# First attention of a two-layer kernel: query halves share PV's columns and the output projection's rows, V is made for two heads in one call, and Q and Y take turns in the score banks

## The diff under test

- PV: the two column halves of MISC take the two query halves, where they took even and odd key blocks. PV of an item is one chain of eight steps. It starts when the item is transposed whole, so the transposed tiles get a third buffer.
- Output projection: it takes 64 rows for each query half and writes the bank pair 2 and 3, where it took 128 rows (the sum of even and odd blocks) and wrote MISC twice. One normalisation of 512 columns and one addition of 1024 stand for two of 512 each.
- V: one call has the columns of two heads (128) and four key blocks, where a call had 64 columns and four key blocks; an item has one call, where it had two.
- Q of the next item is projected as a whole into the bank pair 0 and 1, where it was two calls into MISC. Its high and low part are one instruction each on ScalarE and VectorE.
- Q and Y take each one place of the score ring in an item, so 16 scores and two guests go round three pairs. `ring(v)` gives the pair.
- The copy of the biases (`bcur`) is gone, and the loads of weights and the broadcasts of the reciprocals are set in new places.

```diff
+            (r16(16384, 4096).bitcast(F32), r16(20480, 4096).bitcast(F32)))]
...
+        def ring(v):
+            at = v + (1 if v >= 1 else 0) + (1 if v >= 5 else 0)
+            return 2 * (at % 3)
+
+        Y_PAIR, Q_PAIR = 2, 0
...
@@ ScalarE @@
+                    if s in (1, 2) and nxt:
+                        high_k(n + 1, s - 1)
                     if later:
+                        keep_t(m, (s + 5) % 8, 0)
                     if own:
+                        exponent(n, s, 0)
+                    if s == 2 and nxt:
+                        high_q(n + 1)
...
@@ VectorE @@
+            def low_q(m):
+                dve.wait_ge(s_qhi_ok, m + 1)
+                V.scalar_tensor_tensor(out=QT[m % 2][:, 1, :], in0=PS[:, Q_PAIR:Q_PAIR + 2, :].rearrange("p a b -> p (a b)"),
...
+                    if s == 7 and prv:
+                        normalise(n - 1)
+                    if s == 0 and 1 <= n <= last0 - 2:
+                        keep_v(n + 1)
                     if own:
+                        maximum(n, s, 0)
                     if own if s else prv:
+                        weigh(n if s else n - 1, (n if s else n - 1) % 2, (s + 7) % 8)
+                    if s == 0 and n >= 2:
+                        add_out(n - 2)
+                    if s in (1, 2) and nxt:
+                        low_k(n + 1, s - 1)
                     if own:
+                        maximum(n, s, 1)
+                    if s == 2 and nxt:
+                        low_q(n + 1)
...
@@ TensorE @@
+            def scores(n, s, p):
...
+                if v == 0:
+                    pe.wait_ge(s_klo_ok, 2 * (n + 1))
+                    pe.wait_ge(s_qlo_ok, n + 1)
+                    pe.wait_ge(s_qx_dma, 32 * (n + 1))
+                if v == 3 and n >= 2:
+                    pe.wait_ge(s_y_ok, n - 1)
+                elif v == 7 and n + 1 < last0:
+                    pe.wait_ge(s_qlo_ok, n + 2)
+                elif v in (1, 2, 5, 6):
+                    at_least(pe, s_exp, u - 1)
+                else:
+                    at_least(pe, s_exp, u - 2)
...
+                vt = v_slot(h // 2, b, j // 4)[:, j % 4, 64 * (h % 2):64 * (h % 2) + 64]
+                for half in range(2):
+                    mm = MM(MISC[64 * half:64 * half + 64, :], vt, PT[(2 * n + half) % 3][j // 4][:, j % 4, :],
+                            start=(j == 0), stop=(j == 7))
...
+                for half in range(2):
+                    r = slice(64 * half, 64 * half + 64)
+                    mm = MM(PS[:, Y_PAIR + half, :], wo_s[r, :], on[r, :], start=True, stop=True)
...
+                if part == 1:
+                    pe.wait_ge(s_klo_ok, 2 * m + 1)
...
+                for j in range(4):
+                    at = b * T + (4 * i + j) * 128
+                    mm = MM(MISC[:, j * 128:j * 128 + 128], xT[:, at:at + 128], wv_s[:, :, :].rearrange("p h d -> p (h d)"),
+                            start=True, stop=True)
...
+                for s in range(8):
                     if own:
+                        scores(n, s, 0)
+                    if s == 0 and n >= 2:
+                        to_out(n - 2)
+                    if s == 2 and nxt:
+                        project_q(n + 1)
+                    if 3 <= s < 7 and prv:
+                        values(n - 1, 2 * s - 6)
                     if later:
+                        turn(m, (s + 5) % 8, 0)
                     if own:
+                        scores(n, s, 1)
                     if later:
+                        turn(m, (s + 5) % 8, 1)
+                    if s in (0, 1) and nxt:
+                        project_k(n + 1, s)
+                    if 3 <= s < 7 and prv:
+                        values(n - 1, 2 * s - 5)
+                    if s == 7 and 0 <= n <= last0 - 3:
+                        project_v(n + 2)
```

More of the change, by code:

```diff
@@ L177, in two_layers @@
         s_y_ok = sem("s_y_ok")
[L178 to L181, removed]
+        s_khi_ok = sem("s_khi_ok")
+        s_klo_ok = sem("s_klo_ok")
+        s_qx_dma = sem("s_qx_dma")
+        s_q_mm = sem("s_q_mm")
+        s_k0_mm = sem("s_k0_mm")
+        s_qhi_ok = sem("s_qhi_ok")
+        s_qlo_ok = sem("s_qlo_ok")
         s_v_mm = sem("s_v_mm")
@@ L184, in two_layers @@
         s_row_dma = sem("s_row_dma")
-        s_rb_dma = [sem(f"s_rb_dma{i}") for i in range(2)]
+        s_rb_dma = [[sem(f"s_rb_dma{i}{j}") for j in range(2)] for i in range(2)]
         s_yt_mm = sem("s_yt_mm")
@@ L283, in two_layers, with v_slot @@
         last0 = 2 * H0
[L285 to L299, removed]
+        def v_slot(p, b, i):
+            return VS[(0, 4)[p % 2] if (b, i) == (0, 0) else 2 * b + i]
+        def ring(v):
+            at = v + (1 if v >= 1 else 0) + (1 if v >= 5 else 0)
+            return 2 * (at % 3)
+        Y_PAIR, Q_PAIR = 2, 0
         def at_least(eng, done, count):
@@ L390, in swap_q @@
[L390 to L403, removed]
-                if own:
[L405 to L419, removed]
@@ L421, in _, with spread_r @@
-            heads(sp, item)
+            def spread_r(n, half):
+                sp.wait_ge(s_rr_ok, 8 * n + 4 * half + 4)
+                if n >= 1:
+                    sp.wait_ge(s_rb_dma[(n - 1) % 2][half], 16 * ((n - 1) // 2 + 1))
+                sp.dma_start(scr[half].rearrange("(p t) -> p t", t=4), rr[:, n % 2, 0, 4 * half:4 * half + 4]).then_inc(s_row_dma, 16)
+                sp.wait_ge(s_row_dma, 16 * (2 * n + half + 1))
+                if n >= 2:
+                    sp.wait_ge(s_on_ok, n - 1)
+                sp.dma_start(RB[n % 2][64 * half:64 * half + 64, :],
+                             scr[half:half + 1, :].to_broadcast([64, HF])).then_inc(s_rb_dma[n % 2][half], 16)
@@ new lines, in swap_q @@
+            def swap_q(m):
+                p = m % 2
+                sp.wait_ge(s_qlo_ok, m + 1)
+                sp.dma_start(QX[p][0:64, :, :], QT[p][64:128, :, :]).then_inc(s_qx_dma, 16)
+                sp.dma_start(QX[p][64:128, :, :], QT[p][0:64, :, :]).then_inc(s_qx_dma, 16)
+            for n in range(-1, last0 + 1):
+                h, b = divmod(n, 2)
+                own = 0 <= n < last0
+                if own and b == 0 and h + 1 < H0:
+                    sp.wait_ge(s_wqs_ok, h + 1)
+                    sp.dma_start(wq_raw[:, :], a["L0_attn_Wq"][h + 1]).then_inc(s_ld_wq, 16)
+                if n >= 1:
+                    spread_r(n - 1, 1)
+                if own and b == 1 and h >= 1:
+                    sp.wait_ge(s_y_mm, 2 * h)
+                    for k in range(2):
+                        sp.dma_start(wo_s[64 * k:64 * k + 64, :], a["L0_attn_Wo"][h * D0:h * D0 + D0, :]).then_inc(s_ld_wo, 16)
+                if own and b == 0 and h + 1 < H0:
+                    sp.wait_ge(s_k0_mm, 2 * (n + 2))
+                    sp.dma_start(wk_s[:, :], a["L0_attn_Wk"][h + 1]).then_inc(s_ld_wk, 16)
+                if own and n % 4 == 2 and n + 2 < last0:
+                    sp.wait_ge(s_v_mm, n + 2)
+                    sp.dma_start(wv_s[:, :, :], a["L0_attn_Wv"][(n + 2) // 2:(n + 2) // 2 + 2].rearrange(
+                        "h e d -> e h d")).then_inc(s_ld_wv, 16)
+                if n + 1 < last0:
+                    swap_q(n + 1)
+                if own:
+                    spread_r(n, 0)
@@ L513, in subtract @@
                 P.tensor_tensor(e1, e1, e2, ALU.subtract).then_inc(s_sub_ok, 1)
[L515 to L519, removed]
+            scale_q(0)
+            for n in range(last0):
+                h, b = divmod(n, 2)
                 for s in range(8):
                     subtract(n, s)
-                    if s == 6 and b == 0 and nxt and (not isinstance(h, int) or h < H0 - 1):
+                    if s == 6 and b == 0 and h + 1 < H0:
                         scale_q(h + 1)
-            scale_q(0)
-            heads(pool, item)
-            pool.wait_ge(s_pv_mm, 2 * last0)
+            pool.wait_ge(s_pv_mm, last0)
             fi = t3[:, 0:4, :].rearrange("p a c -> p (a c)").rearrange("p (k m) -> p k m", k=2)
@@ L641, in _, with exponent @@
                 A.activation(dst, PS[0:np, bank, :], ACT.Copy).then_inc(s_wprep_ev, 1)
-            def exponent(n, u3, s, p):
+            def exponent(n, s, p):
                 u = 16 * n + 2 * s + p
-                bank = 2 * ((u3 + 2 * s + p) % 3)
+                bank = ring(2 * s + p)
                 act.wait_ge(s_max, u + 1)
@@ L672, in item, with high_k @@
-            def item(h, b, u3):
-                prv, own, nxt = flags(h, b)
-                n = 2 * h + b
-                for s in range(8):
[L676 to L681, removed]
+            def high_k(m, part):
+                act.wait_ge(s_k0_mm, 2 * m + part + 1)
+                if part == 0:
+                    at_least(act, s_fill, 16 * (m - 1))
+                A.activation(KT[m % 2][:, part, 0, :], MISC, ACT.Identity,
+                             bias=bqk[:, m // 2, 1 + part:2 + part]).then_inc(s_khi_ok, 1)
@@ L682, in item, with high_q @@
```

(216 more changed lines are left out.)

97 lines of the change are left out of this document (17 added, 80 removed).

## What the kernel has to compute

```python
Q = einsum('bse,hec->bhsc', X, Wq) + bq     # c = 128: two queries of 64
K = einsum('bse,hec->bhsc', X, Wk) + bk     # c = 128: two keys of 64
V = einsum('bse,hed->bhsd', X, Wv) + bv     # d = 64
A1, A2 = Q1 @ K1.T * s, Q2 @ K2.T * s
P = softmax(A1) - lam * softmax(A2)
O = P @ V
Y = concat_heads(O) @ Wo + bo
```

## Baseline

| | us |
|---|---|
| median of 3 runs | 1952.58 (1950.86 to 1955.32) |
| the profiled execution | 1949.7 |
| its span | 1947.9 |
| TensorE matmul, busy | 1638.4 (84%) |
| VectorE, busy | 1444.0 (74%) |
| ScalarE, busy | 1251.4 (64%) |
| GpSimd, busy | 974.5 (50%) |

### Its profile

One profiled execution on the slowest core, in us unless ns is written; L12 is line 12 of the kernel. 1 busy time (PEld: TensorE's weight loads), 2 busy tenths in 40 slices (PEclk: granted clock), 3 DMA queues, 4 the chain that ended last, 5 costly groups with the idle time before them and its releaser, 6 DMA issues.

```text
span 1947.9 us, 27210 instructions
## 1 busy us (share of the span) xinstructions
PE 1638.4 (84%) x9867; PEld 673.2 (35%) x9867; DVE 1444.0 (74%) x2199; ACT 1251.4 (64%) x2078; POOL 974.5 (50%) x637
## 2 busy tenths in 40 slices
PE   2899999999999999999999999834585778778753
PEld 1334434444444444343444344323441222222112
DVE  2678777777777777777787777596679888888408
ACT  1677777777777777777777777611051777777641
POOL 1577777777777777777777777630000011111110
PEclk8899999999999999999999999966685999999976
DMA  3111111111111111111111111100010000000000
GB/s 95 31 28 33 33 34 33 30 31 33 32 31 35 31 30 33 28 32 38 28 33 33 33 33 26 21 2 0 1 32 7 7 13 13 17 14 13 13 12 22
DMA packets 68107, 50.82 MB, mean 26 GB/s; under 512 B 27187, under 2 KB 56918, under 8 KB 67974
## 3 DMA queue, kind: packets, MB, share of 16 engines
q1 hardware_dynamic: 67974, 49.07, 11.0%
HBM read 28.79 MB, written 1.31 MB: 15 GB/s over the span
## 4 chain that ended last, share of the span: by engine, by line
PE 60%; issue 15%; DVE 12%; ACT 9%; POOL 2%; SPq 2%; DMA 0%; POOLq 0%; ACTq 0%; DVEq 0%
PE PS L1209 14%; PE PS L1221 13%; PE PS L1232 13%; ACT ering L649 4%; PE PS L1251 4%; PE PS L1241 3%; PE PS L1259 3%; DVE mxp L1110 2%; ACT va L660 2%; PE PS L1245 2%; DVE on L850 2%; PE PS L1478 2%; PE PS L1422 2%; ACT ering L759 1%; DVE st L797 1%
## 5 line engine op out<-in xcount | busy, mean ns | idle before, releaser
L825 DVE TENSOR_REDUCE nmx<-PS 128x1 f32<-128x1024 f32 x512 | 625.5, 1222 | 212.2 <-PE PS L1210 206.4
L513 POOL TENSOR_TENSOR ering<-ering 128x1024 f32<-128x1024 f32 x256 | 603.8, 2358 | 21.4
L649 ACT ACTIVATE ering<-PS,nmx 128x1024 f32<-128x1024 f32 x512 | 572.5, 1118 | 2.9 <-DVE nmx L825 2.1
L511 POOL TENSOR_SCALAR ering<-ering,rho 128x1024 f32<-128x1024 f32 x256 | 286.4, 1119 | 301.5 <-DVE rho L834 301.5
L1209 PE MATMUL PS<-region 64*128 64x512 f16 x1536 | 419.3, 380 | 1.8 <-ACT ering L649 1.8
L1210 PE MATMUL PS<-region 64*128 64x512 f16 x1536 | 419.4, 380 | 0.0
L1110 DVE TENSOR_REDUCE mxp<-PS 128x2 f32<-128x1024 f32 x256 | 303.8, 1219 | 58.9 <-PE PS L1463 55.2
L1221 PE MATMUL PS<-ident,ering 128*128 128x128 f32 x2048 | 330.7, 284 | 11.4 <-ACT t L660 2.5
L759 ACT ACTIVATE ering<-PS 128x1024 f32<-128x1024 f32 x256 | 254.2, 1023 | 119.2 <-PE PS L1446 119.2
L1221 PEld LDWEIGHTS PS<-ident,ering 128*128 128x128 f32 x2048 | 222.2, 140 | 303.3 <-POOL ering L513 99.1
L660 ACT ACTIVATE t<-PS 128x512 f32<-128x512 f32 x256 | 152.6, 596 | 88.8 <-PE PS L1221 88.8
(11 more groups left out here) (251 smaller groups left out, 1717.9 us busy)
## 6 DMA issues: line engine op xcount, KB each, us to landing
region<-region SPq DMA_DIRECT2D x128, 128.0 KB, 2.3
osb<-scr SPq DMA_DIRECT2D x32, 256.0 KB, 3.9
rcp<-scr SPq DMA_DIRECT2D x32, 256.0 KB, 3.8
rcp<-scr SPq DMA_DIRECT2D x64, 64.0 KB, 2.0
x<-in_L_attn_X SPq DMA_DIRECT2D x4, 256.0 KB, 3.7
wq_raw<-in_L_attn_Wq SPq DMA_DIRECT2D x16, 64.0 KB, 2.6
wk_s<-in_L_attn_Wk SPq DMA_DIRECT2D x16, 64.0 KB, 1.8
wo_s<-in_L_attn_Wo SPq DMA_DIRECT2D x32, 32.0 KB, 2.9
```

Of the source, the lines that this page charges most:

```text
L511: P.tensor_scalar(e2, e2, rho[:, s:s + 1], 1.0, ALU.mult, ALU.mult).then_inc(s_scl_ok, 1)
L513: P.tensor_tensor(e1, e1, e2, ALU.subtract).then_inc(s_sub_ok, 1)
L649: A.activation((E1, E2)[p][s % 4], PS[:, bank:bank + 2, :].rearrange("p a b -> p (a b)"), ACT.Exp, bias=nmx[:, 2 * s + p:2 * s + p + 1], s ...
L825: V.tensor_reduce(nmx[:, 2 * s + p:2 * s + p + 1], PS[:, bank:bank + 2, :].rearrange("p a b -> p (a b)"), AX.X, ALU.max, negate=True).then ...
```

## Forecast, written ahead of the run

TensorE was taken as the limit in the first attention's 32 items. From 1952.6 us, 54 us of saved matmul time (1.7 us an item) went off and 11 us of new waits came on: about 1909 us, range 1890 to 1932.

## Measured

The edit saved 2.4% of the run time.

The changed kernel takes 1904.12 us (median of 4 runs, 1902.17 to 1904.48) against 1951.72 us for the kernel before, timed beside it: a ratio of 0.9759, 95% interval 0.9729 to 0.9789. It is faster by some 47 us.

The account below looks back on a forecast made before the run.

Parts of the forecast that it names:

- TensorE is the limit, VectorE has room: First attention's 32 items: TensorE, busy 294.85 of 300 us, bounds them; VectorE, at 232.32, sheds a normalisation and stays below.
- The output projection gives 1.0 us an item: Output projection on TensorE: two 64-row matmuls side by side remove the second call of 1.02 us, 1.0 us an item.
- V gives 0.7 us an item: V on TensorE: one call of 1.0 to 1.2 us replaces two of 0.93 us, so 0.7 us an item goes.
- PV and Q keep their time: PV and the query projection on TensorE: both keep their matmuls, so neither adds to the 1.7 us an item saved.
- New waits cost 0.3 to 0.4 us an item: Waits coming into TensorE's row, at the score ring and K's halves: 0.3 to 0.4 us an item, 11 us in all.
- the chain of maximum and exponential: Score ring while Q or Y holds a pair: TensorE's 3 to 4 us of other work just covers 1222 plus 1118 ns.
- K's second half waits for the low part of the first: K projection: its second half waits for VectorE's low part, behind the exponential and 1024 wide addition; perhaps half a microsecond.
- The way to the other side: Score ring and K's halves: two pairs aren't enough, 2.5 us of waits an item, ending near 1978 us; slower given 0.09.

## Looking back

### Why the prediction was right, and where it missed

The forecast was 1909 us, in a range of 1890 to 1932; the kernel took 1904.12 us against 1951.72 us before. **The main cause is that two groups of matmuls on TensorE, which has hardly any idle time in the first attention (busy 294.85 of 300 us before), became half as long: the output projection went from 1.97 to 0.95 us an item, and V from 1.87 to 0.99 us.** With the output projection put back to two matmuls over all 128 rows the changed kernel took 1930.0 us. With V put back to matmuls of 64 columns it took 1929.9 us. With both put back it took 1956.1 us, more than before (ratio 1.0022, 1.0011 to 1.0032).

- **TensorE is the limit, VectorE has room: right.** An extra VectorE operation of 1.14 us an item, about as long as the normalisation that was shed (1.11 us), left the time at 1904.3 us.
- **The output projection gives 1.0 us an item: right.** Its share of an item fell from 1.97 to 0.95 us. Undoing it alone costs 0.90 us an item, since two such matmuls in a row take 1.82 us, where two single ones among other work took 1.02 and 0.97 us. The Trainium skill, page "TensorEngine Tiling (Array Packing)", section "Theoretical Speedup", gives up to 2x where one dimension is 64 or less. The trace agrees: 1.82 to 0.96 us is 1.9x.
- **V gives 0.7 us an item: the term was sized too small.** It gave 0.88 us. The prediction allowed a call with twice the columns 1.0 to 1.2 us; it took 0.99 us. For these 128x128 float32 weights a record's cost barely depends on its columns: 0.114 us with 64, 0.124 us with 128. The Trainium skill, page "TensorE: Matmul & The Clock Gate", section "LDWEIGHTS (loading the stationary operand)", gives the load of 128 weight columns as 128 / 1.2 = 107 ns. By that page an estimate of eight loads is 0.85 us. The traces show more: the load records of a call are busy for 0.97 us, with 64 columns as with 128, and since eight loads of 192 ns make 1.54 us, they overlap. The calls themselves take 0.93 us with 64 columns and 0.99 us with 128. This fits calls that are bound by their weight loads; no run changed the loads alone.
- **PV and Q keep their time: nearly.** PV went up by 0.15 us an item, because two of its steps that stood back to back are now apart. Q went down by 0.11 us, because its two matmuls now stand together.
- **New waits cost 0.3 to 0.4 us an item: the net was right by luck.** The new waits are 0.81 us an item, twice the forecast: 0.44 us at scores, for an exponential, and 0.37 us at transposes, for a copy. Against them an old wait of 0.44 us is gone, which TensorE had for VectorE's normalisation ahead of the second output projection; the prediction gave that nothing. So scores and transposes with their waits went up by 0.40 us only. The step that failed is the claim that nothing is lost on the chain of maximum and exponential while Q holds a pair of banks of the score ring, since TensorE's other work just covers it. That work does cover the two operations. What was overlooked is ScalarE's fixed order: the exponential stands behind a copy of transposes, which TensorE delivered behind the 1.82 us query projection. With the transposes moved ahead of the query projection, and the ring as it was, the exponential was done 1.1 us before the scores that need it, and the time fell to 1888.2 us (ratio 0.9674 to before).
- **K's second half waits for the low part of the first, behind the exponential and the 1024 wide addition, and this may cost half a microsecond: the wait was right, its reasons wrong.** K's second half follows within 0.2 us on the end of that low part. The changed kernel shows 0.37 us of it one group earlier, at the transposes. With the addition moved behind the maximum these came in time, K's second half itself waited 0.48 us, and the period stayed 36.19 us (1906.3 us in all). In both kernels the low part comes on VectorE right behind the maximum of score product 2 and the softmax weights, when ScalarE's high part is already done. No run moved it ahead of that maximum.
- **The way to the other side, 2.5 us of waits an item, did not come.** The new waits are 0.81 us an item. With the two shorter groups undone, what is left of the change costs 0.29 us an item, or 37.93 against 37.64 us.

The sum came out 5 us high. V's term accounts for 0.18 us an item or 6 us of it. That the others nearly cancel is luck: the waits in the steady items, as said, and outside them a start that is 6.9 us shorter and an end that is 7.3 us longer, which the prediction did not speak of.

### What to carry to other kernels

When one engine is busy for 98% of a stage, price a change by what leaves or enters that engine's row, from start to start in its timeline. Count the waits of that engine too, those that go as well as those that come. Busy time freed on VectorE bought nothing here. Two ways halve a group on TensorE here: two products with 64 rows side by side in place of a sum over 128 rows, and more moving columns behind each weight load when the records are short. When you move a long group on the limiting engine, follow each in-order queue that it feeds: a copy that arrives late holds back an exponential that was ready, and the wait then shows on a buffer that seems too scarce.

### What the runs showed that was not expected

- Short float32 records with 128 weight columns cost nearly the same with 64 moving columns (0.114 us) as with 128 (0.124 us), and their weight loads are busy for the same 0.97 us in eight records.
- A pair of full-row matmuls of 512 columns in a row costs 1.82 us, but two single ones between other groups cost 1.02 and 0.97 us. Splitting a group costs some 0.1 to 0.2 us.
- A wait is not always shown at what holds it. The changed kernel's profile puts 0.37 us on the copy out of bank 6, and with that copy in time TensorE waited 0.48 us at the same place of an item for the low part of K, one group later.
- Effects on TensorE's row added up to the last digit of the period: with the longer output projection alone an item took 0.90 us more, with the longer V alone 0.84 us more, and 36.19 + 0.90 + 0.84 = 37.93 us; with both it took 37.93 us. The whole time did not add up as well: 0.29 us an item more than before would be 9 us in 32 items, and 3.4 us were measured, since the items next to both ends of the loop take less than the full period (36.17 and 36.46 us).
